# One graph layer, fp32: other block widths, a centred embedding by matmul, four alternations a block

### What is the reference?

```python
def _layernorm(x, axis=-1, eps=1e-05):
    m = jnp.mean(x, axis=axis, keepdims=True)
    v = jnp.var(x, axis=axis, keepdims=True)
    return (x - m) / jnp.sqrt(v + eps)
...
        u = par_u[0] * par_u[1] * (diag_u[:, None] * ego_u @ W_u) + ego_u
        i = par_i[0] * par_i[1] * (diag_i[:, None] * ego_i @ W_i) + ego_i
        e = jnp.concatenate([u, i], axis=0)
        h = adj @ (adj.T @ e)
        mu = jnp.mean(h, axis=-1, keepdims=True)
        var = jnp.var(h, axis=-1, keepdims=True)
        out = (h - mu) * jax.lax.rsqrt(var + LN_EPS) * ln_gamma + ln_beta + res
        return out
    x = _layernorm(x + _L0_gnn_ref(x, adj, ...), axis=-1)
```

### Which lines change?

- The first 512 columns are cut in 128 and 384 instead of 256 and 256.
- The weights are centred in place on VectorE; a second matmul (`c2`, the centring matrix) gives the centred x in PSUM, so that scaling and one addition on VectorE give the centred e. GpSimd has no part in it but making `c2`.
- Products and multiplies alternate every four slots in blocks of 512, and in a new order in the small ones.
- The second chunks of the last two blocks are added up in the same PSUM banks, the last block's first chunk runs ahead of four of the slots before it, and its transposes go to other free places.
- The first two groups are normalised further ahead of the end, and seven matmuls that nobody reads stand behind the last product.

```diff
-    WIDTH = [W // 2, W // 2] + [W] * (N // W - 1)
+    WIDTH = [W // 4, 3 * W // 4] + [W] * (N // W - 1)
...
-    AT = [0, W // 2] + [0] * (NB - 2)
+    AT = [0, W // 4] + [0] * (NB - 2)
...
-    RSLOTS = NT * W // SLOT
+    LATE = [(PREV, 8, 12), (LAST, 0, 8), (PREV, 12, 16), (LAST, 8, 16)]
...
+        def number(b, k):
+            if b < PREV or k < SA[PREV] and b == PREV:
+                return FIRST[b] + k
+            n = FREE
+            for of, k0, k1 in LATE:
+                if of == b and k0 <= k < k1:
+                    return n + k - k0
+                n += k1 - k0
...
-            if n >= FREE:
-                at = HALF[PREV] * NT * W + (n - FREE) % RSLOTS * SLOT
+            late = n - FREE
+            if 0 <= late < 8 or 12 <= late < 16:
+                at = HALF[PREV] * NT * W + late % 12 * SLOT
+                return ring[:, at:at + SLOT]
+            if late >= 16:
+                at = HALF[LAST] * NT * W + (late - 16) * SLOT
...
+        def moved(b, chunk):
+            return 8 * (b - 1) + 4 * chunk if b < LAST else 8 * (PREV - 1) + 4
...
-            for k in range(NBATCH):
-                pool.wait_ge(e_summed, k + 1)
-                e_k = by_panel(e_all[:, k * BATCH * D:(k + 1) * BATCH * D])
-                nc.gpsimd.tensor_tensor(e_k, e_k, on_rows(e_sum[k % 2]), ALU.add).then_inc(e_ready, 1)
+            nc.gpsimd.memset(c2, 0.0).then_inc(c2_zeroed, 1)
+            pool.wait_ge(c2_zeroed, 1)
+            pool.wait_ge(const_in, 16)
+            for h in range(2):
+                at = slice(h * D, (h + 1) * D)
+                nc.gpsimd.tensor_copy(c2[at, at], fold_sb[at, :]).then_inc(c2_ready, 1)
...
-                    n = 8 * (b - 1) + 4 * chunk + g
+                    n = moved(b, chunk) + g
                     pool.wait_ge(h_moved, n + 1)
-                    if n >= 8:
-                        pool.wait_ge(h_added, n - 7)
+                    if b >= 2:
+                        pool.wait_ge(h_added, moved(b - 1, chunk) + g + 1)
...
-                if b + 1 < NB:
+                if b < PREV:
...
-            def add_c(k):
-                pool.wait_ge(gz_ready[k], 1)
-                pool.wait_ge(c_ready, NBATCH)
-                nc.gpsimd.tensor_tensor(rows_of(x_all, k), rows_of(gz_all, k), rows_of(x_all, k), ALU.add).then_inc(z_ready[k], 1)
...
-            add_c(0)
-            add_c(1)
...
-                act.wait_ge(t_used, FIRST[b] + SA[b] * (chunk + 1))
+                act.wait_ge(t_used, number(b, SA[b] * (chunk + 1) - 1) + 1)
...
+            copy_y(1)
             move_sums(0, 1)
-            copy_y(1)
             for b in range(1, NB):
                 move_sums(b, 0)
-                if b + 1 < NB:
+                if b < LAST:
                     copy_y(b + 1)
+                if b < PREV:
                     move_sums(b, 1)
...
             square_z(0)
+            square_z(1)
+            root_z(0)
+            root_z(1)
             square_h(2)
             square_h(3)
-            root_z(0)
-            square_z(1)
...
+            dve.wait_ge(w_in, 32)
+            for h in range(2):
+                at = slice(h * D, (h + 1) * D)
+                nc.vector.tensor_reduce(w_mean[at, :], w_block(h), AXIS.X, ALU.add).then_inc(w_summed, 1)
+            dve.wait_ge(w_summed, 2)
+            nc.vector.tensor_scalar(w_mean, w_mean, -1.0 / D, None, ALU.mult).then_inc(w_meant, 1)
+            dve.wait_ge(w_meant, 1)
+            for h in range(2):
+                mean = w_mean[h * D:(h + 1) * D, :].rearrange("p (g d) -> p g d", d=1).to_broadcast([D, 2, D])
+                nc.vector.tensor_tensor(w_block(h), w_block(h), mean, ALU.add).then_inc(w_ready, 1)
...
-                nc.vector.tensor_tensor(by_panel(e_tmp[k % 2]), by_panel(xw_ps[k % 2][:, :]),
+                e_k = e_all[:, k * BATCH * D:(k + 1) * BATCH * D]
+                nc.vector.tensor_tensor(by_panel(e_k), by_panel(xw_ps[k % 2][:, :]),
                                         on_rows(row_scale[:, k * BATCH:(k + 1) * BATCH]), ALU.mult).then_inc(e_scaled, 1)
                 dve.wait_ge(e_scaled, k + 1)
-                dve.wait_ge(x_in[k], 16)
-                e_k = e_all[:, k * BATCH * D:(k + 1) * BATCH * D]
-                nc.vector.tensor_tensor(e_k, e_tmp[k % 2], x_batch(k), ALU.add).then_inc(e_added, 1)
-                dve.wait_ge(e_added, k + 1)
-                if k >= 2:
-                    dve.wait_ge(e_ready, k - 1)
-                nc.vector.tensor_reduce(e_sum[k % 2], by_panel(e_k), AXIS.X, ALU.add).then_inc(e_reduced, 1)
-                dve.wait_ge(e_reduced, k + 1)
-                nc.vector.tensor_scalar(e_sum[k % 2], e_sum[k % 2], -1.0 / D, None, ALU.mult).then_inc(e_summed, 1)
+                nc.vector.tensor_tensor(e_k, e_k, xc_ps[k % 2][:, :], ALU.add).then_inc(e_ready, 1)
...
-                if n >= FREE + RSLOTS:
-                    dve.wait_ge(t_used, n - RSLOTS + 1)
+                if n >= FREE + 16:
+                    dve.wait_ge(t_ready, FREE + 12)
+                elif n >= FREE + 12:
+                    dve.wait_ge(t_used, n - 12 + 1)
+                elif n >= FREE + 8:
+                    dve.wait_ge(t_used, FREE)
                 elif n >= FREE:
-                    dve.wait_ge(t_ready, FREE if n < FREE + SA[PREV] else FIRST[LAST])
+                    dve.wait_ge(t_ready, FREE)
...
-            y_after = {R: 0, FIRST[1] + R: 1, FIRST[2]: 2}
-            for b in range(3, LAST):
+            y_after = {R: 0, FIRST[1] + R // 2: 1, FIRST[2]: 2}
+            for b in range(4, LAST):
                 y_after[FIRST[b - 1] + SA[b - 1] + R] = b
-            y_after[FIRST[LAST] + 1] = LAST
+            y_after[FREE + 8] = LAST
+            y_after[FIRST[3]] = 3
...
-                    if 3 <= b < 3 + NBATCH and k == SA[b] + R:
+                    if 3 <= b < 3 + NBATCH and k == SA[b] + 4:
                         mean_c(b - 3)
+            for b, k0, k1 in LATE:
+                for k in range(k0, k1):
+                    if number(b, k) in y_after:
+                        turn_y(y_after[number(b, k)])
+                    turn(b, k)
...
+            add_c(0)
             invert(1)
             scale_g(1)
+            add_c(1)
+            reduce_z(0)
+            invert_z(0)
+            reduce_z(1)
+            invert_z(1)
...
             dve.wait_ge(t_used, FIRST[NB])
-            dve.wait_ge(h_added, 8 * LAST - 8)
+            dve.wait_ge(h_added, moved(PREV - 1, 1) + 4)
             for g in range(4):
                 last = nc.vector.tensor_tensor(sums_of(1, g), sums_in(LAST, 1, g), sums_of(1, g), ALU.add)
             last.then_inc(h_last, 1)
-            reduce_z(0)
-            invert_z(0)
-            reduce_z(1)
...
             add_c(2)
-            invert_z(1)
             invert(3)
             scale_g(3)
             add_c(3)
             reduce_z(2)
+            invert_z(2)
             reduce_z(3)
-            invert_z(2)
             invert_z(3)
...
-                    pe.wait_ge(e_scaled, k - 1)
+                    pe.wait_ge(e_ready, k - 1)
+                if k == 1:
+                    pe.wait_ge(scale_ready, 2)
                 g = 0 if k * BATCH < NU else 1
                 for j in range(BATCH // 2):
-                    mm = pe.matmul(xw_ps[k % 2][:, j * P:(j + 1) * P], xt_sb[k % 2][:, j * P:(j + 1) * P],
-                                   w2[:, g * P:(g + 1) * P], start=True, stop=True)
+                    at = slice(j * P, (j + 1) * P)
+                    pe.matmul(xw_ps[k % 2][:, at], xt_sb[k % 2][:, at], w2[:, g * P:(g + 1) * P], start=True, stop=True)
+                    mm = pe.matmul(xc_ps[k % 2][:, at], xt_sb[k % 2][:, at], c2, start=True, stop=True)
...
-                    if chunk == 1:
-                        pe.wait_ge(h_moved, 8 * (b - 2) + 4 + g + 1)
+                    pass
...
-                                           by_half[rows, i, h], start=(m == 0), stop=(m == WIDTH[b] // Q - 1))
+                                           by_half[rows, i, h], start=(m == 0 and (b, chunk) != (LAST, 1)),
+                                           stop=(m == WIDTH[b] // Q - 1 and (b, chunk) != (PREV, 1)))
...
             turn_x(0)
-            turn_x(1)
-            pe.wait_ge(w_in, 32)
-            pe.wait_ge(w_zeroed, 1)
-            embed(0)
             spread_vec()
             turn_diag()
+            turn_x(1)
+            pe.wait_ge(w_ready, 2)
+            pe.wait_ge(w_zeroed, 1)
+            pe.wait_ge(c2_ready, 2)
+            embed(0)
+            embed(1)
             turn_x(2)
-            embed(1)
+            behind(0, 0)
+            embed(2)
             turn_x(3)
-            embed(2)
+            behind(0, 1)
+            embed(3)
             turn_x(4)
-            embed(3)
-            behind(0, 0, 1)
+            behind(0, 2, 3)
             embed(4)
-            behind(0, 2, 3, 4, 5, 6, 7, 8, 9)
-            behind(1, 0, 1)
-            chunk(0, 0)
-            behind(1, 2, 3, 4)
```

(149 more changed lines are left out.)

### Where does the old version spend its time?

The page is one execution under the profiler, slowest core; times in us unless marked ns, Lnnn a source line. Parts: engine busy times, 40 slices in busy tenths (PEclk is TensorE's granted clock), DMA queues, the critical chain, the costliest instruction groups (busy, mean ns, idle before and its releaser), DMA issues.

```text
span 412.5 us, 15127 instructions
## 1 busy us (share of the span) xinstructions
PE 389.0 (94%) x7046; PEld 260.3 (63%) x7046; DVE 265.5 (64%) x258; ACT 107.8 (26%) x267; POOL 92.3 (22%) x105
## 2 busy tenths in 40 slices
PE   7969999979999999999999999999999999999981
PEld 6856766555666656665666666556566656666771
DVE  2996750591376484948558493946749483999555
ACT  2112220701340161143016113401611340153232
POOL 0310030203058303204030411403041130303232
PEclk9998999998999999999999999999999999999975
DMA  8999999999267959795886979598697969000003
GB/s 251 348 349 362 385 386 386 386 384 387 104 224 289 310 207 378 246 388 195 327 305 214 377 244 387 174 349 287 229 331 252 390 227 336 2 4 5 2 27 102
DMA packets 61300, 108.63 MB, mean 263 GB/s; under 512 B 2219, under 2 KB 15148, under 8 KB 61238
## 3 DMA queue, kind: packets, MB, share of 16 engines
q1 hardware_dynamic: 60784, 107.49, 73.2%
q10 hardware_dynamic: 454, 0.19, 0.2%
HBM read 106.35 MB, written 1.31 MB: 261 GB/s over the span
## 4 chain that ended last, share of the span: by engine, by line
PE 82%; DVE 10%; issue 2%; ACT 2%; DMA 1%; POOL 0%; ACTq 0%; DVEq 0%
PE psum L638 40%; PE psum L677 39%; DVE turned L489 5%; ACT y_rep L371 2%; PE psum L691 2%; PE psum L699 1%; DMA ring<-in_weights_dram 1%; DVE e_all L467 1%; DVE stat L471 1%; DVE ring L462 1%; DVE stat L520 0%; DVE h_sums L574 0%; POOL h_sums L313 0%; DVE x_all L563 0%; DVE y_rep L554 0%
## 5 line engine op out<-in xcount | busy, mean ns | idle before, releaser
L489 DVE STREAM_TRANSPOSE turned<-ring 128x1280 f32<-128x1280 f32 x136 | 192.6, 1477 | 63.2 <-PE psum L677 63.1
L638 PE MATMUL psum<-ring,e_all 128*64 128x256 f32 (+1 forms) x1760 | 180.0, 363 | 1.4 <-POOL e_all L288 0.6
L677 PE MATMUL psum<-turned,y_rep 32*64 32x320 f32 x4352 | 160.3, 434 | 8.1 <-issue 4.7
L638 PEld LDWEIGHTS psum<-ring,e_all 128*64 128x64 f32 x1760 | 120.6, 138 | 61.7 <-issue 12.5
L677 PEld LDWEIGHTS psum<-turned,y_rep 32*64 32x64 f32 x4352 | 99.3, 133 | 65.2 <-issue 16.8
L313 POOL TENSOR_TENSOR h_sums<-h_new,h_sums 128x320 f32<-128x320 f32 x76 | 63.6, 870 | 280.6 <-ACT h_new L384 280.6
L371 ACT COPY y_rep<-y_own 32x256 f32<-32x256 f32 (+1 forms) x160 | 62.7, 392 | 94.8 <-DVE y_own L499 92.9
L384 ACT COPY h_new<-psum 128x320 f32<-128x320 f32 x76 | 30.5, 428 | 166.8 <-PE psum L677 146.7
L499 DVE STREAM_TRANSPOSE y_own<-psum 128x256 f32<-128x256 f32 (+1 forms) x11 | 4.6, 418 | 61.3 <-PE psum L638 61.3
L489 DVE STREAM_TRANSPOSE ring<-ring 128x1280 f32<-128x1280 f32 x24 | 33.7, 1473 | 0.3
L677 PE MATMUL psum<-ring,y_rep 32*64 32x320 f32 x768 | 26.6, 429 | 0.0
(11 more groups left out here) (52 smaller groups left out, 77.4 us busy)
## 6 DMA issues: line engine op xcount, KB each, us to landing
ring<-in_adj_dram SPq DMA_DIRECT2D x90, 1024.0 KB, 11.3
ring<-in_adj_dram SPq DMA_DIRECT2D x20, 512.0 KB, 9.2
x_all<-in_x_dram SPq DMA_DIRECT2D x5, 256.0 KB, 6.1
out_dram<-x_all SPq DMA_DIRECT2D x2, 384.0 KB, 2.5
out_dram<-x_all SPq DMA_DIRECT2D x2, 256.0 KB, 2.4
ring<-in_constants_dram ACTq DMA_DIRECT2D x1, 96.0 KB, 3.2
ring<-in_weights_dram ACTq DMA_DIRECT2D x2, 32.0 KB, 4.4
ring<-in_diags_dram ACTq DMA_DIRECT2D x1, 20.0 KB
```

Of the source, the lines that this page charges most:

```text
L489: nc.vector.transpose(slot(n).rearrange("p (m t i) -> p t m i", i=Q, m=GA), of.rearrange("p t (m j) -> p t m j", j=Q)).then_inc(t_ready, 1)
L638: mm = pe.matmul(y_ps(b)[D * c:D * (c + 1), 0:cols], e_all[:, t * D:(t + 1) * D], panels(b)[:, t, cols * c:cols * (c + 1)], start=(t == 0) ...
L677: mm = pe.matmul(h_ps(b, chunk)[g][D * h:D * (h + 1), 0:PW], y_rep[b % 2][rows, m * D:(m + 1) * D], by_half[rows, i, h], start=(m == 0), s ...
```

### How fast was the old version?

| what | us |
|---|---|
| time, median of 3 (lowest to highest) | 414.15 (411.35 to 415.26) |
| the profiled execution, its own time | 414.31 |
| the profiled execution, its span | 412.5 |
| TensorE busy in the span | 389.0 (94%) |
| TensorE, matmuls for y (L638) | 180.0 |
| TensorE, products (L677), both slot places | 160.3 + 26.6 |
| VectorE busy | 265.5 (64%) |
| ScalarE busy | 107.8 (26%) |
| GpSimd busy | 92.3 (22%) |

### What happened to the run time?

The kernel now needs 1.4% more time.

The changed kernel takes 418.6 us (median of 4, 417.25 to 420.41), the kernel before beside it 412.75 us. The ratio is 1.0142, with a 95% interval of 1.0092 to 1.0193: slower, by 1.4% at the median. The profiled execution of after took 420.41 us and spans 418.6 us, that of before 414.31 and 412.5.

A forecast was written before the change was run, and what follows sets the result against it. The prediction took TensorE, 94% busy, to bound nearly the whole span. Its terms, +1 - 5.3 - 2.8, made about 7 us less than 414.15, so 407.0 us, range 401.0 to 412.0.

The forecast's parts named there:

- the start: Up to block 2's first product: an earlier first y against costlier multiplies, embedding and block junction; counted as 1 us worse.
- the steady stage: Later blocks: VectorE always catches up, saving about 7.7 us of losses; more alternations cost 2.4; net 5.3 us less.
- the end: Last sums: seven spare matmuls fill TensorE's gap and two groups' normalisation moves ahead of it; 2.5 to 3 us less.
- The embedding: Before the first product: TensorE gets ten microseconds' worth of embedding instead of five; no separate price.
- multiplies of 64 columns cost no less than those of 128: In the small first blocks: probably no cheaper, since the weight loads stay; no separate price.
- the change reaches a first y sooner: Before the first product, which waited 2.89 us for y copies: y comes sooner, a multiply covers its copies; no separate price.
- the price of an alternation: In the later blocks: twice as many alternations, estimated at 0.15 us a pair, 2.4 us in all.
- strongest rival: Small first blocks and doubled embedding leave TensorE late at low clock; alternations cost more than stalls removed; about 418; slower: 0.07.
- the two later terms: The steady stage, 5.3 us less, and the end, 2.8 us less.

### Why was the prediction wrong?

It forecast 407.0 us, from +1 at the start, -5.3 in the steady stage and -2.8 at the end. The measured time is 418.6.

**The main cause: TensorE stands still, and then runs at half clock, between block 1 and block 2.** The changed order puts block 2's first product right behind block 1's last. ScalarE can copy the new y only from the start of block 1's last product on, and has 6.63 us of copies and then the moving of sums to do, against 4.56 us of product. TensorE idled 3.26 us, and the 128 product instructions behind the wait took 9.28 us, at a granted clock of 0.50 from 90 to 95 us. With two loads of the next block multiplied in between, and nothing else changed, the wait was gone, the same 128 took 6.37 us at a clock of 1.00 (single waits for moved sums are in both), and the kernel took 412.6 us: 6.0 of the start's 11.2 us came back. By the traces these are 3.3 us of wait and 2.9 of low clock; no run parted the two. The order alone, put into a kernel with the first blocks and the embedding of before, brought the same wait of 3.26 us and the same fall of the clock, and cost 3.0 us (410.44 against 407.4), less than 6.0 because the order that it replaced there had stalls of its own. The Trainium skill's page TensorE: Matmul & The Clock Gate, in its section HAM oscillation — how this bites in real kernels, tells of the same pattern: a wait between two bursts of matmuls makes the next burst start cold. The trace agrees, with 0.50 behind the wait, and 1.00 in the same place once the wait was covered.

**The step that failed is the first one, "I count the start as 1 us worse".** It named this junction, and then gave it no price of its own. The row for the price was there: 16 copies of about 0.4 us, 6.6 in all, stood beside a product of 4.5 in the trace of before, and there two loads lay between the products. The low clock behind this wait, 2.9 us, was not in the sum either. The start measures 11.2 us (with the embedding and the first blocks and order put back the kernel took 407.4 us).

**The embedding was underrated too.** With the embedding of before put back alone, the changed kernel took 415.57 us, 3.0 less, and it was 3.0 again without the new order (410.35 against 407.4), each time good to 2 or 3 us. The prediction counted ten microseconds of embedding on TensorE instead of five, and gave the difference no price of its own. The size was about right: on the chain the matmuls took 12.0 us instead of 5.5, of which some 2 are low clock at their beginning. TensorE, which had waited for VectorE in this stage, became the one that is waited for. VectorE came to its first transposes at 27.42 us instead of 23.90, and the first product started at 34.3 instead of 31.1 us. Loading the constants first again did not help: 418.88 us.

**The first blocks and the rest of the order: about 2 us, cause read from the traces only.** With the blocks and the order of before the kernel took 410.35 us, 8.25 less than 418.6. Less the 6.0 of the junction, 2.2 are left, hardly clear of noise. The prediction said that multiplies of 64 columns cost no less than those of 128. They do: 112 instructions took 4.32 us (0.0386 each) against 96 in 5.80 (0.0604), so a block of 128 and one of 384 multiply in about the time of two of 256. The other half of that step, "the change reaches a first y sooner", failed. TensorE had the first y multiplied at 29.75 us, but VectorE, behind the embedding, had four transposes (5.69 us) to do ahead of it and turned y only at 33.0. TensorE stood still for 4.58 us, against 1.97 with the blocks and order of before and the same new embedding. The slow run behind the wait is not new: it cost 1.7 us here (4.04 instead of 2.34) and 1.7 before (6.26 instead of 4.56).

**The steady stage: right mechanism, less than half the size.** The term that was mis-sized is the price of an alternation. Before, 14 pairs of a whole product (256 instructions, 8.80 us undisturbed) and five loads (8.78) took 253.9 us instead of 246.1, so 7.8 us were stalls behind VectorE. After, one stall of 0.9 was left of them, where VectorE takes row means between two transposes. But a switch between products and multiplies costs more than the 0.15 us a pair that was estimated. Two undisturbed lengths of each give it: 256 product instructions took 8.80 us and 128 took 4.49, so 0.18 is there whatever the length; 80 multiply instructions took 8.78, 48 took 5.33 and 32 took 3.60, which leaves 0.14. That is 0.32 a pair, and 14 extra pairs take back 4.5 of the 7.8. The net is 7.8 - 0.9 - 4.5 = 2.4, where the traces show 2.3 and 5.3 was forecast. The Trainium skill's page TensorEngine Tiling (Array Packing), in its section Key Properties, says that changing the tiling mode drains TensorE. The products use tiles of 32 rows and the multiplies 128, and the constant is there at each change; no run told a drain from another cause of it.

**The end: right.** Before, TensorE idled 1.84 us while VectorE added the last sums, and the normalisation's 40 instructions behind it took 7.8 us at a clock that fell to 0.50. With spare matmuls in that gap the clock stayed at 1.00 and the 40 took 4.6 us. From the start of the last addition to the end of the span it was 15.4 us instead of 18.45: 3.0 less, where 2.8 was forecast. That fits the spare matmuls alone; no run parted them from moving the first two groups' work ahead.

With the start put back, the kernel took 407.4 us, 5.7 less than the 413.09 of before measured beside it, where the two later terms together were forecast at 8.1. The term that had no sum behind it decided the sign. The prediction's strongest rival named about 418 us, and that number came true partly by luck: TensorE was late and at the low clock, as it said, but an alternation did not cost more than the stalls it removed, and the junction, the largest part, was not in it. A chance of 0.07 for slower was far too low, since several new things happened in a stage without a sum.

### What carries over to other kernels?

When work is reordered, write down for each new pair of neighbours what the second needs of other engines, and compare that chain with what runs meanwhile: here 0.45 + 6.63 us, and then the sums, against 4.56. Price a wait of TensorE of several microseconds at the wait and some 2 to 3 us more: the work behind it ran at half clock here, which cost 1.7 us in one place and 2.9 in another. And ask of each wait which engine's order it hangs on: the first y was multiplied early and then lay behind four transposes. Moving mean-taking from VectorE and GpSimd to matmuls cost 3 us here, because TensorE then became the engine that the stage waits for. And alternate only as finely as the slowest helper needs: each change of kind cost 0.14 to 0.18 us here.

### What did the runs show of the hardware?

- Behind a wait of TensorE of 3.26 us the granted clock fell, in two different kernels: 0.50 from 90 to 95 us in one, 0.70 and 0.62 from 80 to 90 us in the other, at the same order of work. The 128 product instructions behind it, single pieces of waiting for sums among them, took 9.28 and 9.01 us, against 6.37 with the same pieces at a clock of 1.00 and 4.56 with none.
- A wait of 1.84 us was enough at the end of the kernel before: 0.73 from 394 to 400 us and 0.50 behind. With matmuls in the gap it was 1.00.
- Pieces of waiting under 1 us did not lower it: in the kernel with the junction covered the clock stayed 1.00 from 80 to 100 us.
- In fp32, each run of products (tiles of 32 rows) carries a constant of 0.18 us, each run of multiplies (128 rows) one of 0.14: 8.80 us for 256 product instructions and 4.49 for 128; 8.78, 5.33 and 3.60 us for 80, 48 and 32 multiply instructions.
- Multiply instructions of 64, 128, 192 and 256 columns took 0.0386, 0.0604, 0.083 (11.93 us for 144) and 0.110 us (8.78 for 80). The narrowest takes 0.64 of the next one's time for half of the columns.
